# A convolution turned around, x loaded in three layouts, and gate and up of the hidden layer in one PSUM bank

## The chip, the cores and the metric

The kernel runs on the 8 cores of one Trainium2 chip. Each core works on 4 of the 32 samples; the cores exchange nothing. The metric is the device time of the slowest core in microseconds: 98.68 us before, the median of 3 runs (98.57 to 98.97).

## What is computed

x is 32 samples of 64 channels and 1,024 positions. The reference, cut to what matters:

```
out = conv1d(x, weight, 9 taps, pad 4, 4 groups) + (c @ c_weight.T)[:, :, None] + bias[None, :, None]
lin(x, wq, A, B) = x @ tile(wq, (1, 4)).T + 0.5 * (x @ A.T) @ B.T
x = x + lin(silu(lin(out, w1q, a1, b1)) * lin(out, w3q, a3, b3), w2q, a2, b2)
att = softmax(MLP(embedding));  y = (att-mixed 64x64 weights) @ x + (att-mixed bias)
scores = softmax(y @ router.T + b);  keep the top 8
x = x + y * sum(kept) + kept @ expert_bias
```

## The kernel before

A core has 256 rows (4 samples of 64 channels) and calls them tokens. Since the weights of the hidden layer repeat four times along their 1,024 inputs, the kernel first adds the four quarters of x (fold on VectorE, to 264 columns with the padding), convolves the sum once, and works from then on with 256 inputs instead of 1,024.

The front on TensorE (calls from line 946 on): warm-up matmuls (keep_warm); turn_x transposes x in 16 tiles, and ScalarE keeps them as xT (keep_xT); conv multiplies the filter taps, as stationary operand, with the folded x in two shifted copies (xs2), 10 matmuls of 256 columns for each pair of samples; conv_out adds the context; turn_conv transposes the result so that positions lie on partitions, and round_xs and low_xs split it into a rounded part and a rest (xsH, xsL).

The LoRA term of the hidden layer does not go through the folded convolution. products multiplies xT with shifted LoRA vectors, products_by_row turns that, VectorE copies it into y2 (four copies), lora_conv applies the taps, VectorE makes zrep, turn_z transposes it, ScalarE rounds it (round_z), VectorE makes zT.

The hidden layer is done in 11 iterations. An iteration has two units of 128 hidden rows and for each a gate and an up part: four quarters (layer(i, q, ...)), each six matmuls of 256 columns (lo x hi, hi x hi, hi x lo, for two tiles of inputs). Its weights come by one DMA, ScalarE rounds them (split_w, wH), VectorE subtracts (split_w, wL). lora adds the rank-4 term with four matmuls of 12 rows, one in each 32-row quadrant of the array. Before, each quarter has its own bank and two iterations are in flight (bank). ScalarE applies Silu to the gate part (gates, line 402), VectorE multiplies by the up part (hidden, line 540), and every four units VectorE folds them (fold_h), ScalarE rounds and VectorE splits them. In the order written out by hand iterations 0 and 1 stand between the steps of the LoRA chain; from iteration 2 on the order is wait for wL, wait for the products two iterations back, lora, four quarters.

Then follow the z2 matmuls (line 855), the second layer (lines 867 to 877), the residual (line 557), the mixing of the second block on GpSimd (lines 332 to 341), the mix_turned matmuls (line 890), the router and the output.

SyncE issues all loads but one in a fixed order, on one queue: x, w of iteration 0 in halves, pack A, the LoRA vectors (ashT), w of 1, the LoRA rows, w of 2 and 3, a2n and so on. ScalarE issues pack B.

## Time and profile before

| | |
|---|---|
| median of 3 runs | 98.68 us |
| the profiled execution | 99.08 us |
| its span on the slowest core (5) | 97.3 us |
| spans of all cores | 95.8 to 97.3 us |
| TensorE busy | 90.3 us (93%) |
| VectorE busy | 62.6 us (64%) |
| ScalarE busy | 47.6 us (49%) |
| GpSimd busy | 11.7 us (12%) |
| moved by DMA | 13.80 MB, none of it a load after 46 us |

A share of busy time says little here by itself, since warm-up matmuls count as busy. Matmuls overlap: each has a duration of its own, and the distance between starts is what one costs. Times in rows of the timeline are from the start of the span.

### The profile page before, as it was taken

The page shows a single profiled execution, that of the slowest core. Times are in us where ns is not written, and L with a number is a line of the kernel's source. Part 1 is how long each engine was busy: PE and PEld are TensorE (multiplying, and loading weights), DVE is VectorE, ACT ScalarE, POOL GpSimd, SP SyncE. Part 2 cuts the span into 40 slices and gives each one's busy share as a digit, 9 for nine tenths or more (in the row PEclk, how much of TensorE's full clock was granted, in tenths as well). Part 3 has the DMA queues.
Part 4 walks back from the last instruction along what each step waited for, and adds up shares of the span by engine and source line. Part 5 has one row for each costly group of instructions (what it writes and reads, how often), then busy time and mean ns, then how long its engine had stood idle before and what let it go on. Part 6 is the DMA issues. An engine that isn't in the chain of part 4 may idle for free.

```text
span 97.3 us, 1906 instructions; the slowest of 8 cores (95.8 to 97.3 us)
## 1 busy us (share of the span) xinstructions
PE 90.3 (93%) x752; PEld 76.4 (79%) x752; DVE 62.6 (64%) x130; ACT 47.6 (49%) x92; POOL 11.7 (12%) x23
## 2 busy tenths in 40 slices
PE   5999999998699999999999999999999999999540
...
GB/s 30 303 170 256 250 274 229 401 364 303 310 293 357 325 333 320 325 327 54 0 7 0 0 0 0 0 0 7 0 0 0 0 0 0 0 0 113 109 3 213
DMA packets 5296, 13.80 MB, mean 142 GB/s; under 512 B 756, under 2 KB 1656, under 8 KB 5288
## 3 DMA queue, kind: packets, MB, share of 16 engines
...
HBM read 12.64 MB, written 1.05 MB: 141 GB/s over the span
## 4 chain that ended last, share of the span: by engine, by line
issue 44%; PE 15%; DMA 13%; SPq 11%; POOL 9%; DVE 3%; ACT 1%; DVEq 1%; POOLq 0%
DMA pc<-packC 13%; PE ps L890 4%; SPq L273 3%; POOL mixed L332 3%; SPq L280 3%; SPq L291 2%; POOL mixed L334 2%; POOL mixed L336 2%; PE ps L912 2%; PE ps L867 1%; PE ps L943 1%; POOL agg L339 1%; PE ps L869 1%; PE ps L868 1%; SPq L285 1%
## 5 line engine op out<-in xcount | busy, mean ns | idle before, releaser
L815 PE MATMUL ps<-xsH,wL 128*128 128x256 f32 x88 | 24.1, 296 | 0.0
L816 PE MATMUL ps<-xsH,wH 128*128 128x256 f32 x88 | 22.7, 280 | 0.0
L815 PEld LDWEIGHTS ps<-xsH,wL 128*128 128x128 f32 x88 | 16.5, 187 | 1.4
L821 PE MATMUL ps<-xsL,wH 128*128 128x256 f32 x88 | 17.5, 279 | 0.0
L816 PEld LDWEIGHTS ps<-xsH,wH 128*128 128x128 f32 x88 | 16.6, 188 | 0.0
L821 PEld LDWEIGHTS ps<-xsL,wH 128*128 128x128 f32 x88 | 13.5, 187 | 0.0
L402 ACT ACTIVATE hr<-ps 128x256 f32<-128x256 f32 x22 | 8.2, 382 | 9.6 <-PE ps L821 8.3
L524 DVE TENSOR_TENSOR wL<-wraw,wH 128x1024 fp32r<-128x1024 f32 x9 | 11.0, 1223 | 2.3 <-ACT wH L389 2.3
L427 ACT ACTIVATE flT<-ps 128x512 f32<-128x512 f32 (+1 forms) x5 | 2.5, 509 | 16.8 <-PE ps L890 16.7
L389 ACT ACTIVATE wH<-wraw 128x1024 fp32r<-128x1024 f32 x10 | 10.5, 1052 | 0.1
L739 PE MATMUL ps<-warm 128*128 128x128 bf16 x110 | 9.6, 265 | 1.0 <-POOL warm L315 1.0
L540 DVE TENSOR_TENSOR hr<-hr,ps 128x256 f32<-128x256 f32 x22 | 8.8, 418 | 2.5 <-PE ps L821 2.5
L739 PEld LDWEIGHTS ps<-warm 128*128 128x128 bf16 x110 | 9.2, 122 | 1.0 <-POOL warm L315 1.0
L867 PE MATMUL ps<-w2H,hsH 128*128 128x512 f32 x20 | 8.5, 424 | 0.0
L332 POOL TENSOR_TENSOR mixed<-pc,attB 128x520 f32<-128x520 f32 x2 | 3.0, 1480 | 45.3 <-issue 45.2
L869 PE MATMUL ps<-w2H,hsL 128*128 128x512 f32 x20 | 7.9, 396 | 0.0
L868 PE MATMUL ps<-w2L,hsH 128*128 128x512 f32 x20 | 7.9, 394 | 0.0
L407 ACT ACTIVATE w2H<-w2raw 128x1024 fp32r<-128x1024 f32 x6 | 6.3, 1049 | 0.0
L607 DVE TENSOR_TENSOR w2L<-w2raw,w2H 128x1024 fp32r<-128x1024 f32 x5 | 6.0, 1216 | 0.0
L867 PEld LDWEIGHTS ps<-w2H,hsH 128*128 128x128 f32 x20 | 3.8, 188 | 1.4 <-DVE hsL L552 0.4
L748 PE MATMUL ps<-xs,pb 128*64 128x256 f32 x40 | 4.8, 384 | 0.0
L807 PE MATMUL ps<-zT,BT 12*128 12x256 f32 x44 | 4.0, 370 | 0.7 <-DVE zT L659 0.7
...
## 6 DMA issues: line engine op xcount, KB each, us to landing
...
w2raw<-w SPq DMA_DIRECT2D x7, 512.0 KB, 19.0
...
pc<-packC SPq DMA_DIRECT2D x1, 596.0 KB, 12.3
...
```

The costliest lines, as they stand in the source:

```text
L389: act.activation(wH[:, i % WRING], wraw[:, i], ACT.Copy).then_inc(wH_ok, 1)
L402: act.activation(hr[:, 2 * i + e], ps[:, 4 * (i % 2) + 2 * e, 0:TOK], ACT.Silu).then_inc(gate_ok, 1)
L407: act.activation(to, w2raw[:, s], ACT.Copy).then_inc(w2H_ok, 1)
L524: dve.tensor_tensor(wL[:, i], wraw[:, i], wH[:, i % WRING].bitcast(F32), ALU.subtract).then_inc(wL_ok, 1)
L540: dve.tensor_tensor(hr[:, at], hr[:, at], ps[:, 4 * (i % 2) + 2 * e + 1, 0:TOK], ALU.mult).then_inc(h_ok, 1)
L739: pe.matmul(ps[:, bank, 0:P], warm[:], warm[:], start=True, stop=True)
L815: pe.matmul(bank(i, q), lo, xsH[:, f], start=(f == 0 and not last), stop=False)
L816: pe.matmul(bank(i, q), hi, xsH[:, f], start=False, stop=False)
L821: ins = pe.matmul(bank(i, q), wH[:, i % WRING, at:at + P], xsL[:, f], start=False, stop=(last and f == FT - 1))
L867: pe.matmul(to, hi, w2H[:, s, cols], start=(s == 0), stop=False)
L868: pe.matmul(to, hi, w2L[:, s, cols], start=False, stop=False)
L869: pe.matmul(to, lo, w2H[:, s, cols], start=False, stop=False)
```

## The change

x now comes from memory three times. As xh its even positions lie on partitions 0 to 63 and its odd ones on 64 to 127; folded, this is the stationary operand of conv, and the taps are the moving one, in two sets of 64 columns (twin; the second set is shifted by one tap and made by two ScalarE copies). The result comes out with positions on partitions, so turn_conv, conv_out and the shifted copies go; the context is put into the same banks ahead, by the context matmuls. As xT (1 MB) x comes transposed, so turn_x and keep_xT go. As xn (1 MB) it comes in natural layout, late, into x1, for the residual. The order of loads, of the work on the front, and of the LoRA chain changes: iteration 0 is now done ahead of products. Gate and up of a unit share a bank, so eight units, four iterations, are in flight, one semaphore (unit_ps) tells of both, and the LoRA matmuls of two iterations stand together. The inputs of a tile are now every second position, in the weights too.

```diff
--- before.py
+++ after.py
...
-WARM = 80
-WARM_TURN = 12
-PARTS_X = ((0, 2), (2, 3), (3, 4))
+WARM = 40
+WARM_EARLY = 40
...
+        def unit(at, m):
+
+            i, e = divmod(at, 2)
+            return ps[:, 2 * (i % AHEAD) + e, m * TOK:(m + 1) * TOK]
...
             def load_x(p):
-                for h, (a, b) in enumerate(PARTS_X):
-                    sp.dma_start(xq[:, p, a:b], xq_d[p][:, a:b]).then_inc(in_x[p][h], 16)
+                sp.dma_start(xh[:, 2 * p:2 * p + 2], xh_d[:, 2 * p:2 * p + 2]).then_inc(in_x[p], 16)
 
             load_x(0)
             load_x(1)
             for e in range(2):
                 sp.dma_start(wraw[:, 0, own_w(e)], w_d[0][:, own_w(e)]).then_inc((in_w_half, in_w[0])[e], 16)
-            sp.dma_start(pa[:], packA).then_inc(in_a, 16)
-            sp.dma_start(ashT[:], ash_d).then_inc(in_ash, 16)
             load_w(1)
             sp.wait_ge(zero_lora, 1)
             for q in range(NQD):
                 sp.dma_start(braw[q * QD:q * QD + TERMS * LR], b_d[q]).then_inc(in_lora, 16)
+            sp.dma_start(pa[:], packA).then_inc(in_a, 16)
+            sp.dma_start(ashT[:], ash_d).then_inc(in_ash, 16)
+            sp.dma_start(xT[:], xT_d).then_inc(in_xT, 16)
             load_w(2)
...
+            sp.wait_ge(w_done, 2)
+            for p in range(PAIRS):
+                sp.dma_start(x1[:, p], xn_d[p]).then_inc(in_xn, 16)
...
+            def twin_conv():
+
+                act.wait_ge(in_b, 16)
+                act.activation(twin[LOW:, 1], twin[0:LOW, 0], ACT.Copy).then_inc(twin_ok, 1)
+                act.activation(twin[0:LOW, 1, 1:], twin[LOW:, 0, 0:STEPS - 1], ACT.Copy).then_inc(twin_ok, 1)
...
-                    act.wait_ge(up_ps, 2 * (i - WRING) + 2)
+                    act.wait_ge(*((w_done, i - WRING + 1) if i < WRING + 2 else (unit_ps, 2 * (i - WRING) + 2)))
...
-                    act.wait_ge(gate_ps, 2 * i + e + 1)
-                    act.activation(hr[:, 2 * i + e], ps[:, 4 * (i % 2) + 2 * e, 0:TOK], ACT.Silu).then_inc(gate_ok, 1)
+                    act.wait_ge(unit_ps, 2 * i + e + 1)
+                    act.activation(hr[:, 2 * i + e], unit(2 * i + e, 0), ACT.Silu).then_inc(gate_ok, 1)
...
-            act.dma_start(pb[:], packB).then_inc(in_b, 16)
+            act.dma_start(pb[:, 0:NB], packB).then_inc(in_b, 16)
             act.wait_ge(ones_ok, 1)
             spark_of(0, ACT.Gelu)
-            shift(0)
-            keep_xT(0)
-            shift(1)
-            act.wait_ge(cb_ok, 2)
-            conv_out(0)
-            keep_xT(1)
+            twin_conv()
             act.wait_ge(in_w_half, 16)
             act.activation(wH[:, 0, own_w(0)], wraw[:, 0, own_w(0)], ACT.Copy).then_inc(wH_half, 1)
-            conv_out(1)
             round_xs(0)
-            hidden_cond(0)
             act.wait_ge(in_w[0], 16)
             act.activation(wH[:, 0, own_w(1)], wraw[:, 0, own_w(1)], ACT.Copy).then_inc(wH_ok, 1)
             round_xs(1)
+            split_w(1)
+            hidden_cond(0)
+            round_lora()
             hidden_cond(1)
             act.wait_ge(yT_ps, 1)
             act.activation(yst[:], ps[:, 6, 0:TOK], ACT.Copy).then_inc(yst_ok, 1)
             spark_of(2, ACT.Silu)
-            split_w(1)
-            round_lora()
+            split_w(2)
             round_z()
-            split_w(2)
             for i in range(UP):
...
+                own = slice(2 * p, 2 * p + 2)
+                dve.wait_ge(in_x[p], 16)
+                dve.tensor_tensor(half[:, own], xh[:, own, 0:2], xh[:, own, 2:FOLD], ALU.add).then_inc(folded, 1)
+                dve.wait_ge(folded, p + 1)
+                dve.tensor_tensor(xs[:, own], half[:, own, 0], half[:, own, 1], ALU.add).then_inc(xs_ok, 1)
...
+                dve.wait_ge(in_xn, 16 * (p + 1))
+                dve.tensor_tensor(x1[:, p, cols], ps[:, ffn_bank(p, cols.start // BANK), own], x1[:, p, cols], ALU.add).then_inc(x1_ok, 1)
...
+            dve.wait_ge(in_b, 16)
+            dve.tensor_copy(four[:], pb[0:NS, FB["four"]].rearrange("k (b m) -> k b m", m=1).to_broadcast([NS, NS, P])).then_inc(four_ok, 1)
+            dve.wait_ge(cbT_ps, 1)
+            dve.tensor_tensor(cbT[:], ps[0:NS, 3, 0:CH], B("bias", slice(0, NS)), ALU.add).then_inc(cbT_ok, 1)
             fold(0)
             fold(1)
-            dve.wait_ge(cb_ps, 1)
-            dve.tensor_scalar(cb4[:], ps[:, 2, F:F + PAIRS], B("cbias"), float(FOLD), ALU.add, ALU.mult).then_inc(cb_ok, 1)
-            dve.tensor_scalar(cbn[:], ps[:, 2, F:F + PAIRS], B("cbias"), None, ALU.add).then_inc(cb_ok, 1)
-            dve.wait_ge(in_ash, 16)
-            dve.tensor_reduce(partA[:], ashT[:, :, PAD:YC:TAPS].rearrange("p t r -> p r t"), AX.X, ALU.add).then_inc(partA_ok, 1)
             split_w_half(0, 0)
             low_xs(0)
             split_w_half(0, 1)
             low_xs(1)
+            split_w(1)
+            dve.wait_ge(cb_ps, 1)
+            dve.tensor_scalar(cbn[:], ps[:, 2, F:F + PAIRS], B("cbias"), None, ALU.add).then_inc(cb_ok, 1)
+            dve.wait_ge(bH_ok, 1)
+            dve.scalar_tensor_tensor(BT[:], bH[:].bitcast(F32), A("blo"), braw[:], ALU.mult, ALU.add).then_inc(BT_ok, 1)
+            dve.wait_ge(in_ash, 16)
+            dve.tensor_reduce(partA[:], ashT[:, :, PAD:YC:TAPS].rearrange("p t r -> p r t"), AX.X, ALU.add).then_inc(partA_ok, 1)
             dve.wait_ge(sumA_ps, 1)
...
-            split_w_half(1, 1)
-            dve.wait_ge(bH_ok, 1)
-            dve.scalar_tensor_tensor(BT[:], bH[:].bitcast(F32), A("blo"), braw[:], ALU.mult, ALU.add).then_inc(BT_ok, 1)
             dve.wait_ge(zhi_ok, 1)
...
+            def context(p):
+
+                for a in range(2):
+                    pe.matmul(sample_bank(p, a), four[:, 2 * p + a, :], cbT[:].rearrange("k (f o) -> k f o", f=1).to_broadcast([NS, 2, CH]),
+                              start=(a == 0), stop=False, skip_group_check=True)
+
+            def conv(p):
+                pe.wait_ge(xs_ok, p + 1)
+                for a in range(2):
+                    for j in range(STEPS):
+                        ins = pe.matmul(sample_bank(p, a), xs[:, 2 * p + a, j:j + P], twin[:, :, j, :], start=False, stop=(j == STEPS - 1),
+                                        skip_group_check=True)
+                ins.then_inc(conv_ps, 1)
...
+            def lora(i, m, e, last):
+
+                own = e + i % 2 * 2
+                k = slice(own * QD, own * QD + TERMS * LR)
+                ins = pe.matmul(unit(2 * i + e, m), BT[k, i // 2 * 2 + m, :], zT[k, :], start=(m == 0 and not last), stop=last,
+                                skip_group_check=True)
+                if last and m:
+                    ins.then_inc(unit_ps, 1)
...
+                if last and m:
+                    ins.then_inc(unit_ps, 1)
+                if q == NQD - 1 and not last:
+                    ins.then_inc(w_done, 1)
...
+            keep_warm(WARM_EARLY, 0)
             pe.wait_ge(in_b, 16)
-            turn_x(0)
-            conv(0, range(STEPS))
-
+            pe.matmul(ps[0:NS, 3, 0:CH], B("condT"), B("cwT"), start=True, stop=True).then_inc(cbT_ps, 1)
             cond = B("condT").rearrange("d (p a) -> d a p", a=2)
             for a in range(2):
                 ins = pe.matmul(ps[halves[a], 2, F:F + PAIRS], B("cwT"), cond[:, a], start=True, stop=True, skip_group_check=True)
             ins.then_inc(cb_ps, 1)
-            turn_x(1)
-            conv(1, range(STEPS))
-            turn_conv(0)
+            keep_warm(WARM, 0)
+            pe.wait_ge(cbT_ok, 1)
+            pe.wait_ge(four_ok, 1)
+            for p in range(PAIRS):
+                context(p)
+            pe.wait_ge(twin_ok, 3)
+            for p in range(PAIRS):
+                conv(p)
+            pe.wait_ge(wL_half, 1)
+            pe.wait_ge(xsH_ok, PAIRS)
+            layer(0, 0, False)
+            layer(0, 1, False)
+            pe.wait_ge(wL_ok, 1)
+            layer(0, 2, False)
             pe.wait_ge(in_a, 16)
-            pe.wait_ge(xT_ok, 2 * PAIRS)
             hidden_cond(0)
-            products(range(4))
-            turn_conv(1)
-            products(range(4, LT))
+            layer(0, 3, False)
+            products(range(LT))
             hidden_cond(1)
             pe.wait_ge(partA_ok, 1)
             pe.matmul(ps[:, 5, 32:32 + LR], ones[:], partA[:], start=True, stop=True).then_inc(sumA_ps, 1)
+            pe.wait_ge(wL_ok, 2)
+            layer(1, 0, False)
+            products_by_row()
             attention()
-            pe.wait_ge(xsH_ok, PAIRS)
-            pe.wait_ge(wL_half, 1)
-
-            layer(0, 0, False)
-            products_by_row()
-            layer(0, 1, False)
+            layer(1, 1, False)
             lora_conv()
-            pe.wait_ge(wL_ok, 1)
-            layer(0, 2, False)
+            layer(1, 2, False)
             turn_z()
-            layer(0, 3, False)
+            layer(1, 3, False)
             pe.wait_ge(attl_ok, 1)
-            pe.wait_ge(wL_half, 2)
-            layer(1, 0, False)
             pe.wait_ge(sumA_ok, 1)
+            pe.wait_ge(wL_ok, 3)
+            for q in range(2):
+                layer(2, q, False)
             pe.wait_ge(BT_ok, 1)
             pe.wait_ge(zT_ok, 1)
-            lora(0, True)
-            lora(1, True, range(1))
-            lora(1, False, range(1, NQD))
-            for q in range(1, NQD):
-                if q == 2:
-                    pe.wait_ge(wL_ok, 2)
-                layer(1, q, True)
-            for i in range(2, UP):
+            for i in range(2):
+                for m in range(2):
+                    for e in range(2):
+                        lora(i, m, e, True)
+            for m in range(2):
+                lora(2, m, 0, True)
+                lora(2, m, 1, False)
+                for e in range(2):
+                    lora(3, m, e, False)
+            for q in range(2, NQD):
+                layer(2, q, True)
+            pe.wait_ge(wL_ok, 4)
+            for q in range(NQD):
+                layer(3, q, True)
+            for i in range(AHEAD, UP):
+                if i % 2 == 0:
+                    both = range(i, min(i + 2, UP))
+                    pe.wait_ge(h_ok, 2 * (both.stop - AHEAD))
+                    for m in range(2):
+                        for ahead in both:
+                            for e in range(2):
+                                lora(ahead, m, e, False)
                 pe.wait_ge(wL_ok, i + 1)
-                pe.wait_ge(h_ok, 2 * (i - 1))
-                lora(i, False)
                 for q in range(NQD):
                     layer(i, q, True)
```

TensorE, the front up to iteration 1, before. pb holds the taps (L748) or the identity (L759, L766), pa the MLP weights.

```order
L739 MATMUL ps<-warm 128x128 x80
L759 MATMUL ps<-pb,xq 128x128 x6
L748 MATMUL ps<-xs_76,pb 64x256 x10
...
L766 MATMUL ps<-pb,cs 128x128 x2
L774 MATMUL ps<-xT,ashT 64x256 x4
L829 MATMUL ps<-h1T,pa 128x4
L968 MATMUL ps<-partA,ones 128x4
L835 MATMUL ps<-pa,h2T 4x8
L836 MATMUL ps<-pa,ones 4x8
L815 MATMUL ps<-xsH,wL 128x256
```

The same place now; L735 is the convolution, L744 the products, L803 the MLP.

```order
L728 MATMUL ps<-cbT,four 128x128 x4
L735 MATMUL ps<-pb,xs 128x128 x20
L786 MATMUL ps<-xsH,wL 128x256
...
L803 MATMUL ps<-pb,pa 128x4
...
L744 MATMUL ps<-xT,ashT 64x256 x8
L803 MATMUL ps<-h1T,pa 128x4
L948 MATMUL ps<-partA,ones 128x4
L786 MATMUL ps<-xsH,wL 128x256
...
L752 MATMUL ps<-pa,yst 128x36 x2
L809 MATMUL ps<-pa,h2T 4x8
```

The products moved from ahead of the first hidden matmul to behind all four quarters of iteration 0.

VectorE from the end of the LoRA chain to iteration 3, before and then now.

```order
L652 SCALAR_TENSOR_TENSOR zrep<-ps,cbz 128x128 x2
L532 TENSOR_TENSOR wL<-wraw,wH 128x512
L657 SCALAR_TENSOR_TENSOR BT<-bH,pa,braw 128x1408
L659 SCALAR_TENSOR_TENSOR zT<-zhi,pa,ps 128x256
L524 TENSOR_TENSOR wL<-wraw,wH 128x1024
L540 TENSOR_TENSOR hr<-hr,ps 128x256 x2
```

```order
L512 TENSOR_TENSOR wL<-wraw,wH 128x1024
L608 TENSOR_SCALAR cbn<-ps,pb 128x2
L610 SCALAR_TENSOR_TENSOR BT<-bH,pa,braw 128x1536
L612 TENSOR_REDUCE partA<-ashT 128x4
...
L639 SCALAR_TENSOR_TENSOR zrep<-ps,cbz 128x128 x2
L643 SCALAR_TENSOR_TENSOR zT<-zhi,pa,ps 128x256
L512 TENSOR_TENSOR wL<-wraw,wH 128x1024
L524 TENSOR_TENSOR hr<-hr,ps 128x256 x2
L651 TENSOR_TENSOR remsum<-hr 128x256
L512 TENSOR_TENSOR wL<-wraw,wH 128x1024
```

BT moved ahead of partA and so ahead of the sum that TensorE's line 948 needs; the wL behind zT is that of iteration 2 in both, but TensorE now stands before it with iterations 0 and 1 done.

SyncE's queue, before and then now; each row is a DMA with partitions x elements of 4 bytes.

```order
L280 DMA xq<-xq 128x264 x2
L285 DMA wraw<-w 128x512 x2
L286 DMA pa<-packA 128x315
L287 DMA ashT<-ash 128x512
L273 DMA wraw<-w 128x1024
L291 DMA braw<-lora 12x1408 x4
L273 DMA wraw<-w 128x1024 x2
L294 DMA a2n<-a 128x44
```

```order
L288 DMA xh<-xh 128x1056 x2
L293 DMA wraw<-w 128x512 x2
L282 DMA wraw<-w 128x1024
L297 DMA braw<-lora 12x1536 x4
L298 DMA pa<-packA 128x443
L299 DMA ashT<-ash 128x512
L300 DMA xT<-xT 128x2048
L282 DMA wraw<-w 128x1024 x2
L303 DMA a2n<-a 128x44
```

w of iteration 1 and the LoRA rows moved ahead of pack A and ashT, and xT stands ahead of w of iterations 2 and 3.

## Rows read from the trace of the kernel before

**Rows 1.** The page: the span, and busy time of each engine

```profile
span 97.3 us, 1906 instructions; the slowest of 8 cores (95.8 to 97.3 us)
PE 90.3 (93%) x752; PEld 76.4 (79%) x752; DVE 62.6 (64%) x130; ACT 47.6 (49%) x92; POOL 11.7 (12%) x23
```

**Rows 2.** The timeline of core 5, TensorE's front: start us, duration us, instruction, count

```profile
1.00 7.44 PE L739 MATMUL ps<-warm 128*128 128x128 bf16 x80 [1.00 <-POOL warm L315]
...
10.59 2.39 PE L748 MATMUL ps<-xs,pb 128*64 128x256 f32 x20
...
16.80 1.08 PE L774 MATMUL ps<-xT,ashT 128*64 128x256 f32 x8
...
20.18 0.39 PE L815 MATMUL ps<-xsH,wL 128*128 128x256 f32 x1
```

**Rows 3.** The timeline, TensorE: iterations 9 and 10 to the z matmuls

```profile
53.16 0.38 PE L815 MATMUL ps<-xsH,wL 128*128 128x256 f32 x1
53.38 0.28 PE L816 MATMUL ps<-xsH,wH 128*128 128x256 f32 x1
...
55.86 0.40 PE L821 MATMUL ps<-xsL,wH 128*128 128x256 f32 x2
56.18 0.39 PE L807 MATMUL ps<-zT,BT 12*128 12x256 f32 x4
56.51 0.38 PE L815 MATMUL ps<-xsH,wL 128*128 128x256 f32 x1
...
59.53 2.37 PE L855 MATMUL ps<-hr,a2T 128*32 128x256 f32 x40
```

**Rows 4.** Half microseconds, warm-up matmuls alone: stretch, busy (x touched), granted clock

```profile
4.50:5.00 0.50, 0.50 (x7) 0.50 (x6) 1.00 1.10 256
...
7.50:8.00 0.50, 0.50 (x13) 0.50 (x11) 1.00 0.91 304
```

**Rows 5.** The timeline, TensorE: eight fp32 matmuls of 128 columns, two instructions each

```profile
76.55 2.05 PE L890 MATMUL ps<-agg,x 128*128 128x128 f32 x16
```

**Rows 6.** The timeline from 21 to 28 us: the LoRA chain and the first group of eight

```profile
21.56 0.22 DVE L642 COPY y<-ps 64x72 f32<-64x72 f32 x1 [0.76 <-PE ps L782]
...
22.62 0.76 PE L789 MATMUL ps<-y,pb 128*64 128x8 f32 x20 [0.30 <-DVE y L646]
...
24.12 0.38 PE L797 MATMUL ps<-pb,zrep 128*128 128x128 f32 x2
...
24.54 0.39 ACT L397 ACTIVATE zhi<-ps 128x256 fp32r<-128x256 f32 x1 [0.65 <-PE ps L797]
...
26.65 0.51 PE L807 MATMUL ps<-zT,BT 12*128 12x256 f32 x8 [0.73 <-DVE zT L659]
...
27.04 0.66 ACT L402 ACTIVATE hr<-ps 128x256 f32<-128x256 f32 x2 [1.17 <-PE ps L807]
27.09 0.39 PE L815 MATMUL ps<-xsH,wL 128*128 128x256 f32 x1
```

**Rows 7.** Groups by line: busy us, mean ns of one, idle before

```profile
L524 DVE TENSOR_TENSOR wL<-wraw,wH 128x1024 fp32r<-128x1024 f32 x9 | 11.0, 1223 | 2.3 <-ACT wH L389 2.3
L389 ACT ACTIVATE wH<-wraw 128x1024 fp32r<-128x1024 f32 x10 | 10.5, 1052 | 0.1
...
L657 DVE SCALAR_TENSOR_TENSOR BT<-bH,pa,braw 128x1408 fp32r<-128x1408 f32 x1 | 1.7, 1679 | 0.0
...
L393 ACT ACTIVATE bH<-braw 128x1408 fp32r<-128x1408 f32 x1 | 1.4, 1363 | 0.0
```

**Rows 8.** The timeline, VectorE: the score behind GpSimd's mixing

```profile
75.42 0.48 DVE L713 SCALAR_TENSOR_TENSOR score<-ps,agb,pc 128x64 f32<-128x64 f32 x2 [1.39 <-POOL agb L341]
```

**Rows 9.** The timeline, GpSimd: its copy of a2n, on core 5 and core 2

```profile
19.76 0.77 POOL L324 COPY a2T<-a2n 128x704 f32<-128x704 f32 x1 [17.01 <-DMA a2n<-a]
...
20.98 0.77 POOL L324 COPY a2T<-a2n 128x704 f32<-128x704 f32 x1 [18.23 <-DMA a2n<-a]
```

**Rows 10.** The page: GB/s moved in each of 40 slices of 2.43 us

```profile
GB/s 30 303 170 256 250 274 229 401 364 303 310 293 357 325 333 320 325 327 54 0 7 0 0 0 0 0 0 7 0 0 0 0 0 0 0 0 113 109 3 213
```

185 lines of the change are left out of this document (62 added, 123 removed).

## The prediction

> **What bounds the kernel now.** I read the page first: span 97.3 us of an execution of 99.08 us, so 1.78 us lie outside the span, and TensorE is busy for 93% of it [rows 1]. Next the timeline of TensorE on the slowest core. It shows where that work is useful: 80 warm-up matmuls start at 1.00, the first convolution at 10.59, the products with the LoRA vectors at 16.80, and the first matmul of the hidden layer only at 20.18 [rows 2]. From there to the last iteration TensorE hardly rests: matmuls of 256 columns start every 0.118 us (53.38 to 55.86, 21 steps), so 24 of them cost 2.83 us, yet an iteration takes 3.35 us (53.16 to 56.51) [rows 3]. The missing 0.52 us is the group of four LoRA matmuls and the two changes into and out of it. Behind the last iteration (59.53 [rows 3]) come work that the change leaves in order, and the end. So two things are open to a gain: how early iteration 4 can start, and what an iteration costs.
>
> Iteration 4 begins before at 59.53 - 3.02 - 6 x 3.35 = 36.4 (3.02 is 56.51 to 59.53 [rows 3]).
>
> **The front.** The change drops 16 transposes of x, 24 warm-up matmuls, the shifted copies and the four turns of the convolution; warm-up is 40 + 40. Warm-up matmuls run at two paces. Seven touch a half microsecond at 4.5 and thirteen at 7.5, at a granted clock of 1.00 in both [rows 4]; less the straddling ones, that is about 107 and 56 ns for 128 columns, the 1.2 and the 2.4 GHz level. All 80, with three small fp32 matmuls between, are through at about 8.5. The context matmuls and the turned convolution are 24 fp32 matmuls, each two instructions of 128 columns as the 8 of L890 are: 2.05 us for 16, 0.128 each [rows 5]. 48 x 0.128 = 6.1 us, done at 14.6. x sums come by then (the second half of x lands by 9.5 before and its fold costs 1.2 us), so they are covered; if x were late, the convolution would move with it, but a later wait takes up to 3 us of that. With 0.4 us of rounding the hidden layer starts at 15.1, five microseconds earlier than 20.18. The three quarters that need nothing else, the first MLP matmul and the fourth quarter end near 18.2.
>
> Then TensorE meets a new wait: the products now read xT as loaded, and stand in order in front of iteration 1. I call the landing of xT L and follow the chain from there.
> - 16 product instructions at 1.08 per 8 [rows 2] overlap to 2.0, and two pairs of small matmuls: L + 2.5.
> - Quarter 0 of iteration 1 (6 x 0.118 = 0.71), products by row and attention (0.7), quarter 1: L + 4.6.
> - The four copies of y on VectorE (21.56 to 22.62 [rows 6], 1.06) can only start after attention's result, about L + 4.1, so the LoRA convolution waits until L + 5.2: a gap of 0.5. It takes 0.7, quarter 2 another 0.7, the turn of z starts at L + 6.65.
> - From that start to its rounding is 0.42 (24.12 to 24.54), the rounding 0.39 [rows 6], zT 0.4, and only behind it on VectorE stands the subtraction that makes wL of iteration 2, 1.22 [rows 7]: L + 9.1. TensorE finished quarter 3 at L + 7.6. A gap of 1.45.
> - Two quarters to L + 10.5, then 16 LoRA matmuls. Eight took 0.44 (26.65 to 27.09), and the first gate began 0.39 after the first of them [rows 6]. The gates of iteration 0 end at L + 11.8, then ScalarE rounds w of iteration 3 (1.05) and VectorE subtracts (1.22) [rows 7]: L + 14.0. TensorE has done the other two quarters by L + 13.0: a gap of 1.0. This is late now because gate and product of iteration 0 stand ahead of that subtraction.
> - Iteration 3 (2.83) and a group of eight: iteration 4 starts at L + 17.4.
>
> For ScalarE and VectorE I followed the same list to iteration 10. Per iteration ScalarE has two roundings of 1.05 [rows 7], gates of 0.66 [rows 6] and half a rounding of h, about 3.0 us, VectorE a subtraction, two products and half a fold, about 2.8. An iteration costs TensorE 3.15 from now on, so both keep ahead and the wait on products two iterations back is free.
>
> **The iterations.** LoRA matmuls now come in groups of eight for two iterations: seven iterations hold two groups of eight and one of four. A group of eight costs 0.52 + 0.11 (0.44 less 0.33, which is 56.18 to 56.51 [rows 3, 6]) = 0.63. Iteration 4 to the first z matmul is 7 x 2.83 + 2 x 0.63 + 0.52 + 0.19 (3.02 less 2.83) = 21.8 us, against 23.1 before: 1.3 us gained. That gate waits for its up part too delays the last gate by 0.7, but fold and z of the last units come two slots later, so it is hidden; its cover is the 2.4 us of z matmuls.
>
> From 59.53 to the end are 37.8 us, unchanged if all shift together. The candidate to stay behind is the GpSimd mixing, which VectorE's score waits for 1.39 us at 75.42 [rows 8]. It hangs on the attention matmul of TensorE and shifts too. The xn loads come behind all weights and end near 50, 25 us before the residual reads them: nothing, and a reason for harm only if the whole queue slips by that. The reads of x1 in place are as long as those of xq. Costs of zero besides: the two copies that build the second filter set (ScalarE idles then), the ones on four partitions, the bank numbers.
>
> Sum: span = L + 17.4 + 21.8 + 37.8 = L + 77.0, time = L + 78.8.
>
> **L.** xT is not in the profile. Behind 4,098 KB of the queues (pack B included) it takes the place that a2n had behind 4,062 KB; a2n is seen as its GpSimd copy starts, 19.76 on core 5 and 20.98 on core 2 [rows 9], 20.3 in the mean of eight. That is the upper bound, 21.0. The lower bound is where xT stops to matter: the first MLP matmul waits for pack A, about 17, then ScalarE's rounding of the LoRA rows (1.36 x 1536/1408 = 1.49) and VectorE's BT (1.68 gives 1.83) [rows 7] stand ahead of the sum that TensorE waits for, at 20.7, as if L were 18.4. Between them I take 19.5 on the slowest core. The rows of x are 4,224 bytes instead of 1,056 and 2,112, and while x came in, in the third slice of 2.43 us, the transfers moved 170 GB/s between 303 and 256 [rows 10]. Filling that hole to 280 moves 0.27 MB, worth 0.9 us; four issues of SyncE fewer stand ahead of the weights, and I count 0.6 for them. Result: **98.3 us**, 0.8 below the profiled execution and 0.4 below the median of 98.68.
>
> The Trainium skill (DMA: Bandwidth & Descriptors, Bandwidth) measures 341 GB/s for one 1 MB transfer and wants transfers of at least that size. By its rate, 4.2 MB take 12.3 us and xT would land near 15, so L would be at its floor and the time 97.2; the rows above say 19.8 to 21.0 for such a place in the queue, and I go by them.
>
> **Rivals.**
> 1. xT comes so early that VectorE's BT bounds (L at 18.4 or less). For it: wider rows, earlier issues. Against it: 229 to 274 GB/s in every slice from 7.3 to 17 us [rows 10], the ones with 4,096-byte rows too. Time 97.2.
> 2. Slower than before: xT arrives late, at 20.9 or beyond, since it is one more megabyte ahead of TensorE's in-order queue. Products, y, z and with them iteration 2 all stand behind it. Time 99.7 at 20.9; it decides against the kernel of before from L = 19.9 (median) and is outside the 0.5% from 20.4. For it: core 2's 20.98; the slowest of eight cores counts.
> 3. The clock. TensorE now idles 1.3 us for xT, then 0.5, 1.45 and 1.0, where before its longest pause there was 0.7 and the granted clock stayed 1.00. If it fell to the 1.2 GHz level over some 6 us of work behind the pauses, 3 us are added: 101.5. Against it: the pauses are parted by dense work. The Trainium skill (TensorE: Matmul & The Clock Gate, HAM oscillation) warns of just such waits on transfers between bursts; no stretch of this trace shows a fall from a wait.
> 4. The layout does not give the early start: the convolution waits for x, or the groups of eight do not run side by side. Then 0.5 to 1.3 us of the gain go: 98.8 to 99.6.
>
> **How the numbers follow.** The forecast has 0.47, rival 1 0.23, rival 2 0.18, rival 3 0.04, rival 4 0.08. A measurement of this kernel tells about 0.5% from no change, 98.2 to 99.2. The forecast's own range is 97.8 to 98.9 (L 19.0 to 20.1); its lower part and rival 1 make faster 0.42; the rest of it and half of rival 4 make same 0.31; the others slower 0.27. Eight in ten: 97.0 to 99.7.
>
> **What would show it.** First hidden matmul near 15; a pause ahead of the products that ends with DMA xT, near 19.5; iteration 4 at 36.9; 6.3 us for two iterations; the first z matmul near 58.7. It is wrong if the products start at once, if the pauses before iterations 2 and 3 are missing, if iterations still cost 3.35, or if granted clock or matmul spacing show the slow level.

## The result, and the profile after

The changed kernel takes **109.64 us** (109.13 to 110.46, four runs) against 98.81 for the kernel before in the same series (98.57 to 98.97): ratio 1.108, interval 1.102 to 1.114, slower. The forecast was 98.3 with 97.0 to 99.7. (Medians in this document are of all runs; ratios and intervals leave out the slow ones, in which one die took over 1% longer than the other at a lower clock or which lay over 1.5% above the fastest of their kernel, so a run in which a core's clock falls can be among those left out.) The loss is 11 us, and the place where it arises is seen as soon as the cores are put side by side. This is the view of spans and mean granted clock by core, of the profiled execution (109.35 us):

```profile
core 0: 96.7 us, clock 1.000
core 1: 99.6 us, clock 0.968
core 2: 107.6 us, clock 0.885
core 3: 98.1 us, clock 0.985
core 4: 100.7 us, clock 0.982
core 5: 96.3 us, clock 0.988
core 6: 100.8 us, clock 0.991
core 7: 97.1 us, clock 0.985
```

All eight cores run the same instructions. Three of them (0, 5, 7) have spans of 96.3 to 97.1, where the kernel before had 95.8 to 97.3 [rows 1]. One has 107.6, and it has the lowest clock. In each of the four runs one or two cores are at 107 to 109 us with a clock near 0.886, and it is not always the same core. The time of a kernel on eight cores is that of its slowest core.

The page of the slowest core, core 2, begins so (compare [rows 1, 10]):

```profile
span 107.6 us, 1791 instructions; the slowest of 8 cores (96.3 to 107.6 us)
...
PE 95.0 (88%) x718; PEld 83.1 (77%) x718; DVE 60.5 (56%) x124; ACT 44.5 (41%) x86; POOL 11.8 (11%) x23
...
PEclk9995555599985557999999999999999999999998
...
GB/s 25 212 253 344 231 314 355 320 329 293 330 355 332 353 335 349 337 320 131 6 0 3 0 0 6 0 0 0 0 0 0 0 6 0 0 0 42 153 0 195
```

TensorE has 34 instructions fewer and is busy 4.7 us longer. The row of the clock says why: two stretches of fives, TensorE at its 1.2 GHz level. The first covers most of the convolution. The timeline of TensorE on core 2 shows what was ahead of it:

```profile
1.00 4.00 PE L723 MATMUL ps<-warm 128*128 128x128 bf16 x40 [1.00 <-POOL warm L327]
8.48 0.37 PE L923 MATMUL ps<-pb 128*4 128x64 f32 x2 [3.48 <-DMA pb<-packB]
...
9.10 4.45 PE L723 MATMUL ps<-warm 128*128 128x128 bf16 x40
13.48 2.07 PE L728 MATMUL ps<-cbT,four 4*128 4x128 f32 x8
15.48 7.56 PE L735 MATMUL ps<-pb,xs 128*128 128x128 f32 x40
23.61 0.35 PE L786 MATMUL ps<-xsH,wL 128*128 128x256 f32 x1 [0.56 <-ACT xsH L385]
```

And the same on core 5, the least disturbed one:

```profile
1.00 4.45 PE L723 MATMUL ps<-warm 128*128 128x128 bf16 x40 [1.00 <-POOL warm L327]
6.26 0.28 PE L923 MATMUL ps<-pb 128*4 128x64 f32 x2 [0.81 <-DMA pb<-packB]
...
10.10 4.73 PE L735 MATMUL ps<-pb,xs 128*128 128x128 f32 x40
15.39 0.36 PE L786 MATMUL ps<-xsH,wL 128*128 128x256 f32 x1 [0.56 <-ACT xsH L385]
...
19.52 1.95 PE L744 MATMUL ps<-xT,ashT 128*64 128x256 f32 x16 [0.86 <-DMA xT<-xT]
...
28.69 0.36 PE L786 MATMUL ps<-xsH,wL 128*128 128x256 f32 x1 [1.50 <-DVE wL L512]
...
30.27 0.75 PE L774 MATMUL ps<-zT,BT 12*128 12x256 f32 x16
...
33.72 0.38 PE L786 MATMUL ps<-xsH,wL 128*128 128x256 f32 x1 [1.09 <-DVE wL L512]
...
36.74 0.51 PE L774 MATMUL ps<-zT,BT 12*128 12x256 f32 x8
...
58.66 2.37 PE L829 MATMUL ps<-hr,a2T 128*32 128x256 f32 x40
```

The 40 early warm-up matmuls end at 5.0 on core 2. Then TensorE waits for pack B: until 8.48 there, until 6.26 on core 5. In the eight cores this pause is 1.54, 3.15, 3.48, 1.20, 3.10, 0.81, 3.14 and 1.57 us. On the cores with over 3 us (1, 2, 4, 6) the work behind it starts late and part of it runs at the slow level: first hidden matmul at 18.7, 23.6, 19.0 and 20.0, against 15.4 to 17.1 on the others. The same 40 instructions of the convolution take 7.56 us on core 2 and 4.73 on core 5.

The wait and the slow level can be told apart. From the end of the wait for pack B to the first hidden matmul TensorE has the same work on every core. It took 9.13 to 9.14 us on cores 0, 5 and 7, 10.50 to 10.63 on cores 1, 3 and 4, 11.39 on core 6 and 15.13 on core 2. A second profiled execution of the change (g0_after_again, below) has 9.13 to 9.14 behind waits of 1.09 to 1.52 us and 10.8 to 13.6 behind waits of 2.38 to 3.61. So a late pack B by itself only shifts this work; with one exception (core 3, 10.50 behind a wait of 1.20) it is the longer waits behind which the work itself is slower.

The windows of core 2 (stretch, length, busy time and instructions touched of PE, PEld, DVE, ACT and POOL, granted clock, DMA share, GB/s):

```profile
5.00:7.50 2.50, 0.00 (x0) 0.00 (x0) 0.00 (x0) 0.00 (x0) 0.00 (x0) 1.00 0.90 246
7.50:10.00 2.50, 1.52 (x15) 1.29 (x16) 1.49 (x4) 0.89 (x2) 0.00 (x0) 0.56 0.99 314
10.00:15.00 5.00, 5.00 (x41) 4.80 (x39) 1.94 (x4) 0.63 (x1) 0.00 (x0) 0.50 1.03 255
15.00:20.00 5.00, 5.00 (x24) 4.78 (x24) 0.00 (x0) 0.00 (x0) 0.00 (x0) 0.50 1.00 364
...
32.50:40.00 7.50, 6.56 (x44) 6.05 (x44) 2.33 (x5) 0.38 (x1) 0.00 (x0) 0.50 1.02 344
```

The clock did not come back when TensorE had work again: it read 0.50 from 10 to 20 us although TensorE was busy in all of it. A second stretch of 10 us follows from 31.7 on, behind a pause of only 0.69 us. In the two stretches (about 13.7 and 10.2 us) TensorE was busy for 12.9 and 9.3 us at half speed, which is 11.1 us more than the same work at full speed. Core 2's span is 11.3 us over core 5's, but not all of that is the clock: pack B ended its wait 2.2 us later on core 2, the way from there to the first hidden matmul took 6.0 us longer, up to the products 0.9 shorter (no wait for xT was left), and the rest 4.0 longer. So the clock cost about 10 us and the later landing the rest.

### The profile page after: what moved, and what is told of

Read it like the earlier page. It is cut to its first block, busy times and chain, and to the rows that moved or that the text cites. A ratio compares the mean times of both kernels' runs of the same rounds, so it can differ in the third digit from the quotient of the medians.

```text
span 107.6 us, 1791 instructions; the slowest of 8 cores (96.3 to 107.6 us)
## 1 busy us (share of the span) xinstructions
PE 95.0 (88%) x718; PEld 83.1 (77%) x718; DVE 60.5 (56%) x124; ACT 44.5 (41%) x86; POOL 11.8 (11%) x23
## 4 chain that ended last, share of the span: by engine, by line
issue 46%; DMA 15%; PE 14%; SPq 10%; POOL 8%; DVE 2%; ACT 1%; DVEq 1%; POOLq 0%
DMA pc<-packC 15%; PE ps L864 4%; SPq L282 3%; POOL mixed L344 3%; POOL mixed L346 2%; SPq L297 2%; POOL mixed L348 2%; PE ps L886 2%; SPq L293 2%; PE ps L841 1%; PE ps L917 1%; POOL agg L351 1%; PE ps L843 1%; PE ps L842 1%; PE ps L874 1%
## 5 line engine op out<-in xcount | busy, mean ns | idle before, releaser
L786 PE MATMUL ps<-xsH,wL 128*128 128x256 f32 x88 | 25.4, 309 | 2.6 <-DVE wL L512 2.0
L787 PE MATMUL ps<-xsH,wH 128*128 128x256 f32 x88 | 24.0, 293 | 0.0
L786 PEld LDWEIGHTS ps<-xsH,wL 128*128 128x128 f32 x88 | 17.7, 202 | 4.0 <-issue 1.9
L792 PE MATMUL ps<-xsL,wH 128*128 128x256 f32 x88 | 18.5, 293 | 0.0
L787 PEld LDWEIGHTS ps<-xsH,wH 128*128 128x128 f32 x88 | 17.9, 204 | 0.0
L792 PEld LDWEIGHTS ps<-xsL,wH 128*128 128x128 f32 x88 | 14.5, 204 | 0.0
L512 DVE TENSOR_TENSOR wL<-wraw,wH 128x1024 fp32r<-128x1024 f32 x10 | 12.2, 1221 | 1.1 <-ACT wH L391 1.0
L735 PE MATMUL ps<-pb,xs 128*128 128x128 f32 x40 | 7.6, 377 | 0.0
L735 PEld LDWEIGHTS ps<-pb,xs 128*128 128x128 f32 x40 | 7.4, 289 | 0.2 <-issue 0.2
L584 DVE TENSOR_TENSOR xsL<-ps,xsH 128x256 fp32r<-128x256 f32 x2 | 0.8, 424 | 10.2 <-ACT xsH L385 10.2
## 6 DMA issues: line engine op xcount, KB each, us to landing
w2raw<-w SPq DMA_DIRECT2D x7, 512.0 KB, 19.1
x<-xn SPq DMA_DIRECT2D x2, 512.0 KB, 10.8
```

The lines of the kernel that those rows point to most:

```text
L512: dve.tensor_tensor(wL[:, i], wraw[:, i], wH[:, i % WRING].bitcast(F32), ALU.subtract).then_inc(wL_ok, 1)
L735: ins = pe.matmul(sample_bank(p, a), xs[:, 2 * p + a, j:j + P], twin[:, :, j, :], start=False, stop=(j == STEPS - 1), skip_group_check=True)
L786: pe.matmul(to, lo, xsH[:, f], start=(f == 0 and m == 0 and not last), stop=False, skip_group_check=True)
L787: pe.matmul(to, hi, xsH[:, f], start=False, stop=False, skip_group_check=True)
L792: ins = pe.matmul(to, wH[:, i % WRING, at:at + P], xsL[:, f], start=False, stop=(last and f == FT - 1), skip_group_check=True)
```

## The experiments

My first theory was that the late pack B is the cause: pause, fall of the clock. The rivals were that later pauses or the work itself bring the fall, and that late data costs the time with the clock as a by-product. Four kernels ran first. Each ratio here is to the kernel before on the same chip.

**e1_warm80.** All 80 warm-up matmuls stand ahead of the wait for pack B.

```diff
-WARM = 40
-WARM_EARLY = 40
+WARM = 0
+WARM_EARLY = 80
```

> The changed kernel with all 80 warm-up matmuls ahead of the wait for pack B (before: 40 ahead of it, 40 behind). Theory 1 (TensorE runs out of its 40 warm-up matmuls at about 5.0 us, stands for 0.8 to 3.5 us until pack B has landed at 6.2 to 8.6, and on some cores its granted clock then falls to 0.5, the 1.2 GHz level, while the convolution runs): the 80 end at 7.5 to 8.5, the pause before pack B is under 1 us on every core, no core has a stretch at 0.5 before 20 us, the convolution takes about 4.7 us on all, the first hidden matmul starts at 15.4 to 16.2 everywhere, and the time is 97 to 99 us. Theory 2 (the fall has another cause: the pauses of 0.7 to 1.5 us around the LoRA products and the first iterations, or the amount of work itself): the first fall stays on one or two cores, and the time stays at 107 to 110. Theory 3 (the lateness of x and pack B in itself costs the time, the clock is a by-product): the time falls by the 40 matmuls' 4 us at most on no core, and stays over 105.

**e2_pb_first.** Pack B goes as the first transfer on SyncE's queue.

```diff
-            act.dma_start(pb[:, 0:NB], packB).then_inc(in_b, 16)
...
+            sp.dma_start(pb[:, 0:NB], packB).then_inc(in_b, 16)
             load_x(0)
             load_x(1)
```

> The changed kernel with pack B as the first transfer on SyncE's queue, ahead of x, instead of on ScalarE's queue beside it; warm-ups 40 + 40 as in the change. Theory 1: pack B lands at 3.5 to 5 us on every core, as in the kernel before (4.43 on core 5); TensorE pauses under 0.7 us after its 40 early warm-ups, no core falls to 0.5 before 20 us, and x lands a fraction of a microsecond later, behind the remaining 40 warm-ups. Time 97 to 99 us. Theory 2 (the fall comes from later pauses or from the work): 107 to 110, with the first fall still there. If pack B lands late here as well (over 6 us), what holds it up is not its place beside x in the queues but the descriptor writing or the fabric as a whole, and the time stays near 107.

**e4_warm60.** A dose between (60 ahead, 20 behind).

```diff
-WARM = 40
-WARM_EARLY = 40
+WARM = 20
+WARM_EARLY = 60
```

> The changed kernel with 60 warm-up matmuls ahead of the wait for pack B and 20 behind it: a dose between the change (40 and 40) and all 80 ahead. Theory 1: the 60 end at 6.0 to 6.8 us, so the longest pause is 1.7 to 2.6 us (pack B at 8.2 to 8.6 on the late cores) instead of 3.5; either no core falls, and the time is 97 to 99, or a single one falls for a part of the convolution, and the time is 99 to 103. The rivals expect what the change shows, 107 to 110, since the number of warm-ups ahead should not matter to them.

Measured: 107.17, 107.54 and 106.11 us, beside 100.05 for the kernel before on that chip. The first theory gave 97 to 99 for the first two, and 97 to 103 for the third, and missed all three. The step that it describes did go: with pack B first, it lands 2.8 to 3.2 us after its issue instead of 5.5 to 7.8, no core pauses for it, and no granted clock is under 1.00 before 20 us. But the convolution then ends early and TensorE stands in front of the next transfer. In the profiled executions four cores of e1_warm80 and four of e2_pb_first fall at 20 to 25 us (two more of e1_warm80, 1 and 3, already at 10 to 12, behind waits of 1.34 and 1.64 us for pack B). Core 4 of e1_warm80, 105.7 us, in the timeline of TensorE:

```profile
17.33 0.39 PE L803 MATMUL ps<-pb,pa 128*128 128x4 f32 x2 [0.79 <-DMA pa<-packA]
...
20.57 2.88 PE L744 MATMUL ps<-xT,ashT 128*64 128x256 f32 x16 [2.05 <-DMA xT<-xT]
```

and in its windows:

```profile
22.00:24.00 2.00, 2.00 (x11) 1.12 (x8) 0.00 (x0) 0.00 (x0) 0.00 (x0) 0.50 0.96 309
24.00:40.00 16.00, 15.06 (x94) 13.95 (x95) 5.70 (x16) 5.86 (x12) 0.77 (x1) 0.50 1.00 333
```

That is the wait of the forecast's third rival, at its place, with 20 us at half clock behind it instead of the 6 that it assumed. The length of one pause does not decide. Core 0 of e1_warm80 fell with no wait for xT at all, behind one of 0.59 us. In e2_pb_first the waits for xT were 1.96, 2.10, 2.07, 2.01, 3.24, 0.97, 2.23 and 2.07 us on cores 0 to 7, and cores 1, 2, 4 and 7 fell while 0, 3, 5 and 6 did not, though core 6 waited longer than three of those that fell. What parts the two groups in this execution is the wait for pack A some 3 us ahead of that for xT: cores 1, 2 and 7 had one of 0.77, 0.49 and 1.20 us, and with it 2.87, 2.56 and 3.27 us of standing still (core 4 had 3.24 for xT alone), while the four that did not fall had 0.97 to 2.23 in all. It does not hold everywhere: core 7 of e1_warm80 fell with 2.11. In the profiled execution of e4_warm60 (104.89 us) cores 5 and 6 fell early, behind pauses of 2.61 and 1.77 for pack B, and no core fell at xT, though core 4 waited 2.08 us there.

**e3_before_wide.** Why is pack B late? The kernel before, with x in the change's wide rows.

```diff
-                for h, (a, b) in enumerate(PARTS_X):
-                    sp.dma_start(xq[:, p, a:b], xq_d[p][:, a:b]).then_inc(in_x[p][h], 16)
+                sp.dma_start(xq[:, p], xq_d[p]).then_inc(in_x[p][0], 16)
```

> The kernel BEFORE the change with x loaded as the change loads it: one transfer for each pair of positions in rows of 4,224 bytes, instead of three with rows of 1,056 and 2,112 bytes. It asks why pack B lands late after the change. Theory 1a (the wide rows of x on SyncE's queue hold back the 1,828-byte rows of pack B on ScalarE's): pack B lands at 6 to 8.5 us instead of 4.4, but the 80 warm-up matmuls that the kernel before has ahead of it last till 7.3 to 8.5, so TensorE pauses little, and the time stays within 0.7% of before (98.1 to 99.5). Rival 1b (pack B is late because the change moves more bytes in all, x in three layouts): pack B lands at 4.4 as before and the time is the same. If a core does fall to the 1.2 GHz level, it should be one whose pack B lands over 2 us after the warm-ups' end.

Measured: 99.77, ratio 0.999 (0.993 to 1.004). From issue to landing, pack B took 4.6, 6.0, 4.2, 5.5, 5.2, 3.7, 4.0 and 6.0 us on cores 0 to 7 of the kernel before, a mean of 4.9. With the wide rows it was 5.2 to 7.0, mean 6.2; with the change 5.5 to 7.8, mean 6.7. So the wide rows of x on one queue account for 1.3 of the 1.8 us, and rival 1b falls. It costs the kernel before nothing that shows, since its 80 warm-up matmuls cover all of it but 0.41 and 0.64 us on two cores.

The theory was now widened to: what costs the time is any stretch in which TensorE stands still early on, whatever it waits for. Four kernels tested that on another chip, the change itself among them.

**g0_after_again.** The changed kernel, unedited (no diff).

> The changed kernel as it is, on the chip that runs the next three, as their measure. In the first four experiments TensorE's granted clock fell in a second place as well: where it waited 2.0 to 2.1 us for xT at 18.5 to 20.8 us; and on all eight cores it read 0.81 from about 42 to 60 us, which the first run of the change had not shown. If the 0.81 belongs to the chip that they ran on, it is here too should this be that chip, and the time is 109 to 112; if it belongs to the edits (80 warm-ups, pack B first), it is not here and the time is 107.5 to 110.5.

Measured: 110.08 (105.65 to 110.39), ratio 1.070 (1.063 to 1.078) from two runs. All eight cores of its profiled run show 0.81 for 7 to 15 us from 46 to 49 us on, so the edits of the first four kernels are not needed for that level. Of it more below.

**g1_fill.** Pack B first, 80 warm-ups, and dummy matmuls in the two waits.

```diff
+            keep_warm(14, 3)
             pe.wait_ge(in_a, 16)
             hidden_cond(0)
             layer(0, 3, False)
+            keep_warm(36, 3)
             products(range(LT))
```

> The changed kernel with pack B first on SyncE's queue, 80 warm-up matmuls ahead of it, and dummy matmuls (14 ahead of the wait for pack A, 36 ahead of the products, 128 columns of zeros each) where TensorE paused 0.8 and 2.1 us. Nothing else is moved, and no data comes earlier. Theory 1' (what costs the time is that TensorE stands still, first for pack B, then for pack A and xT, and that its clock then falls to 0.5 for 3 to 20 us): no core shows a stretch at 0.5 before 85 us, every core's first LoRA product of sixteen starts at 30 to 32.5 us, and the time is 97.5 to 100.5 though 50 matmuls more are done. Theory 2 (the fall comes of the wL pauses of 1.5 and 1.1 us, or of the work): falls at 28 to 40 us stay, 105 to 108. Theory 3 (the lateness of the data costs it, and the clock is a by-product): about the 107 of the two kernels this one is put together from.

Measured: 102.23, ratio 1.033 (1.027 to 1.039). This is the run that decides. Against e2_pb_first nothing arrives earlier and 50 matmuls more are done, yet it is 5 us faster than that kernel was on the other chip (102.23 / 98.94 = 1.033 against 107.54 / 100.05 = 1.075). Against the change on its own chip it is 8 us faster by the medians and 3 to 4% by the ratios (1.070 and 1.033). No core falls at 20 to 40 us. One does fall earlier, against the expectation: core 2, behind a wait of 0.70 us for x, reads 0.50 for about 3 us in 10 to 15 us. The three rows are of TensorE's timeline on core 0: no wait is left in front of the products.

```profile
16.59 0.95 PE L723 MATMUL ps<-warm 128*128 128x128 bf16 x14
...
18.35 2.18 PE L723 MATMUL ps<-warm 128*128 128x128 bf16 x36
20.46 1.95 PE L744 MATMUL ps<-xT,ashT 128*64 128x256 f32 x16
```

The theory that late data itself costs the time expected 107 and falls; so does the one that blames the 1.5 and 1.1 us pauses for weights, which are still in it (1.49 and 1.09 on core 0). The 102.23 is over the expected 97.5 to 100.5, and these windows of core 0 show a part of the difference: by my estimate the 0.81 is worth 0.19 x 12.5 = 2.4 us.

```profile
20.00:40.00 20.00, 17.14 (x172) 14.95 (x170) 12.37 (x27) 10.99 (x23) 0.77 (x1) 1.00 1.00 329
40.00:45.00 5.00, 5.00 (x48) 4.73 (x47) 4.93 (x11) 4.31 (x8) 0.00 (x0) 0.96 1.01 342
45.00:57.50 12.50, 12.50 (x99) 12.21 (x99) 11.09 (x21) 8.89 (x16) 0.00 (x0) 0.81 0.32 117
```

**g2_before_warm40.** The kernel before with 40 warm-up matmuls.

```diff
-WARM = 80
+WARM = 40
```

> The kernel BEFORE the change with 40 warm-up matmuls instead of 80, and nothing else: the shortage of dummy work put into a kernel that has none of the change's other parts. Its pack B lands at 4.4 us, when 40 warm-ups end at about 5.0; x lands after that, so TensorE stands in front of x for 1 to 3 us. Theory 1': one or more cores fall to 0.5 in the convolution (8 to 14 us) or, if the pause goes up to xT, later; time 101 to 108. Theory 2 (the fall belongs to the changed kernel's work, turned convolution or four iterations in flight): no fall, and the time is 97 to 99, since the 80 were not all needed.

Measured: 98.79, ratio 0.992 (0.988 to 0.997). The mechanism is there, in a kernel with no other part of the change, but small: core 3 waits 2.04 us for pack B, falls to 0.50 for about 3 us and has a span of 97.2. The others have 94.1 to 95.2, but for 96.7 on core 5, which waited 1.27 us for pack B and had 0.81 for 7 us (core 4 had that 0.81 too, with a span of 95.0). I had expected 101 to 108 or, by the rival, no fall; both missed, though the rival's time of 97 to 99 came out. The last 40 warm-up matmuls of the kernel before are not needed on a core that finds pack B there, and a fall here ends soon.

**g3_move.** Real work instead of dummies, moved into the waits, and the weight splits of iterations 2 and 3 moved ahead.

```diff
+            pe.wait_ge(wL_ok, 2)
+            layer(1, 0, False)
+            layer(1, 1, False)
             products(range(LT))
...
             pe.wait_ge(wL_ok, 3)
-            for q in range(2):
-                layer(2, q, False)
+            layer(2, 0, False)
+            turn_z()
+            layer(2, 1, False)
...
+            split_w(3)
             for i in range(UP):
```

> The changed kernel with pack B first, 80 warm-ups, and real work where it waited: both first quarters of iteration 1 go ahead of the products (their 2.3 us cover the wait for xT), z is turned between the quarters of iteration 2, and both engines split the weights of iterations 2 and 3 ahead of z and of the iterations (the pauses of 1.50 and 1.09 us). Theory 1': no pause over 1 us after 8 us, so no core falls to 0.5; the first of sixteen LoRA products starts at 29 to 30, iteration 4's at 35 to 36 instead of 37.25, and the time is 94.5 to 97: faster than both kernels. If pack A or xT is still waited for by over 1 us, single cores fall, and it is 100 to 106. If the clock falls though TensorE has no such pause, theory 1' is wrong.

Measured: 100.19, ratio 1.009 (1.006 to 1.012), over the expected 94.5 to 97. Iteration 4 starts near 35 as expected, but all cores have a stretch at 0.81, and cores 0, 3, 4 and 5 fall for about 3.4 us at 25 to 31 us. No pause over 1 us stands ahead of that fall, so my condition "over 1 us" was wrong (the four that kept their clock, 1, 2, 6 and 7, are the ones that waited longest for xT: 1.00, 0.75, 1.71 and 0.64). The windows of core 3:

```profile
25.00:27.50 2.50, 1.64 (x27) 1.58 (x26) 1.71 (x3) 0.03 (x1) 0.00 (x0) 0.88 0.94 317
27.50:30.00 2.50, 2.50 (x21) 2.28 (x23) 1.01 (x2) 1.33 (x2) 0.00 (x0) 0.50 0.95 313
```

TensorE was idle there in two pauses of 0.27 and 0.86 us around 20 narrow matmuls (8 columns). The third set took these away, on a third chip.

**i1_noidle.** The LoRA convolution between the quarters of iteration 2, whose weights are split ahead of y; its last two quarters ahead of the LoRA products. The diff is against g3_move.

```diff
-            lora_conv()
...
             layer(2, 0, False)
-            turn_z()
+            lora_conv()
             layer(2, 1, False)
+            turn_z()
+            layer(2, 2, False)
+            layer(2, 3, False)
```

> g3_move once more, with the small pauses that it kept between 23 and 28 us covered too: both engines split iteration 2's weights ahead of the y copies, the LoRA convolution stands between quarters 0 and 1 of iteration 2, and its quarters 2 and 3 go ahead of the sixteen LoRA products, behind the turn of z. In g3_move four cores fell to 0.5 for about 5 us at 25 to 31 us, after pauses of 0.27 and 0.86 around the 20 narrow products. Theory 1' (the fall needs a stretch with little TensorE work, a pause or narrow products): no core falls before 85 us, and the time is 98 to 99.5 if all cores still show 0.81 for 12 us in the middle, 96 to 97.5 if they do not. If the falls at 25 to 31 us stay with pauses of under 0.3 us left, pauses are not what brings them.

Measured: **98.47**, ratio 0.993 (0.991 to 0.996). It is 0.7% faster than the kernel before, and some 10% under the change by the ratios. No core falls before 85 us in the profiled run, and this chip shows no 0.81. By core:

```profile
core 0: 95.7 us, clock 0.991
core 1: 95.3 us, clock 1.000
core 2: 96.3 us, clock 0.985
core 3: 95.2 us, clock 0.999
core 4: 95.7 us, clock 0.994
core 5: 96.3 us, clock 1.000
core 6: 96.7 us, clock 0.995
core 7: 95.4 us, clock 0.987
```

It is not safe, though: one of its six runs took 105.13 us, with two cores at 102 and a clock of 0.88, and one 101.22. Waits of 0.6 to 1.7 us remain (pack A, xT, weights), which may be what costs it; those two runs have no trace that would show it. The expected 96 to 97.5 was too low by a microsecond: TensorE's timeline on core 1 has waits of 0.59 (xT) and 0.56, 0.57 and 0.93 (weights).

**i2_noidle_warm50.** i1_noidle with 50 warm-ups.

```diff
-WARM_EARLY = 80
+WARM_EARLY = 50
```

> i1_noidle with 50 warm-up matmuls instead of 80. It asks of two things at once, which the windows tell apart. The start: 50 end at about 5.5 to 6, x comes in at 7 to 8.8, so TensorE pauses 1 to 2.5 us ahead of the convolution; by theory 1' some cores fall at 8 to 13 us and the time is 99 to 103. The 0.81 stretch: if it depends on how much TensorE did early on (30 warm-ups fewer), it is shorter or gone; if on the dense iterations themselves, it is as in i1_noidle.

Measured: 98.83, ratio 0.999 (0.996 to 1.002). Six cores fall at 8 to 15 us, behind waits for x of 0.46 to 2.61 us (core 4 the longest; core 5 waited 1.29 and did not fall), but for 3 to 7 us only, and what they lose is nearly what the earlier start gives. The question about 0.81 got no answer, as i1_noidle had none on that chip either.

**i3_rests.** One-row dummy matmuls in the iterations from 4 on, to see whether the dense work brings the 0.81.

```diff
                 for q in range(NQD):
+                    e, m = divmod(q, 2)
+                    for _ in range(2):
+                        pe.matmul(unit(2 * i + e, m)[0:1, 0:P], warm[0:1, 0:1], warm[0:1, :], start=False, stop=False, ...)
                     layer(i, q, True)
```

> i1_noidle with eight one-row dummy matmuls of 128 columns in each of iterations 4 and up (zeros added to the sums), two ahead of each quarter: some 0.47 us of nearly idle array an iteration, which is what the kernel before has there in its separate LoRA products. The granted clock of 0.81 on all cores from about 42 to 58 us was there in every run of the changed kernels on two chips, and hardly in the kernel before. Theory P (the dense iterations themselves bring it, as a limit on what the array draws): the stretch at 0.81 shortens or goes, and the time is equal to i1_noidle's or at most 2 us longer though 64 matmuls (3.8 us) are added. Theory Q (something else brings it): the stretch stays as it is and the time is 3 to 4 us over i1_noidle's.

Measured: 117.8 (112.3 to 118.9). It could not answer its question, since its chip shows no 0.81 without the rests. Two things came out instead. The 56 small matmuls (I had counted 64) cost 11 us, not 3.8 (below), and besides two early falls (cores 3 and 5, at 10 us) cores 2 and 5 fell to 0.50 for some 17 to 20 us from 38 to 40 on, though TensorE had not stopped for longer than 0.93 us since 25.

**k1_before_pb_first.** The kernel before, 40 warm-ups, pack B first.

```diff
-WARM = 80
+WARM = 40
...
-            act.dma_start(pb[:], packB).then_inc(in_b, 16)
...
+            sp.dma_start(pb[:], packB).then_inc(in_b, 16)
             load_x(0)
```

> The kernel BEFORE with 40 warm-up matmuls and pack B as the first transfer on SyncE's queue. With 40 alone (g2_before_warm40) seven of eight cores were 1.7 us earlier than before and one or two, whose pack B was waited for over 2 us, fell to 0.5 and lost that again: 98.8. Theory 1': with pack B first (3.0 us to land) the 40 end after it, x's first third is there soon after, no pause is over 1 us, no core falls, and the time is 96.5 to 97.7, under both kernels. If x's own landing now leaves a pause of over 2 us, single cores fall and it is 98 to 99.5. Rival: the 80 warm-ups are needed in themselves, whatever the pauses; then several cores fall and the time is over 99.

Measured: **98.32**, ratio 0.991 (0.989 to 0.994), no core with a fall before 90 us and no run over 99.25. It is over the 96.5 to 97.7 that I expected, since x becomes the next thing to wait for (0.65, 0.48 and 0.58 us on core 0), and on core 7 ashT (1.48). Of all kernels tried it has the lowest median, level with i1_noidle within the intervals, and it is the steadier one. The rival (80 warm-ups are needed in themselves) falls.

## Why the prediction was wrong

**The step that failed** is in the front: "All 80, with three small fp32 matmuls between, are through at about 8.5". It put the three matmuls that need pack B between two halves of the warm-up and gave their wait no price. The landing of pack B had no term in the sum, although the change put the wait for it at 5.0 us where it had stood behind 80 warm-ups, at about 8.4. It was there to read: in the kernel before pack B took up to 6.0 us from its issue, and the changed rows of x were known. Priced by that alone (landing at 4.4 to 6.7, warm-up done at about 5), TensorE would have stood for up to 1.7 us; measured are 0.8 to 3.5. The wait alone is small beside the miss: what made it dear is the clock behind it.

**The second half of the miss** is the price and the chance of rival 3, the clock. It had 0.04, 101.5 us and "Against it: the pauses are parted by dense work". The change measured 109.64, and on the slowest core the clock cost about 10 us, in two stretches of 13.7 and 10 us where I had put 6 us of work and 3 us of price. Dense work behind a pause did not protect: TensorE was busy for 12.9 and 9.3 us of the two stretches. The pause that the rival named (for xT) was not the one that struck in the change, where pack B's took its place on four of eight cores (core 2 had no wait for xT left); it struck in e1_warm80 and e2_pb_first, when pack B's pause was gone. The trace of before "shows no fall from a wait" because it has no wait over 0.8 us behind the warm-up, which is no evidence that a longer one is harmless. The Trainium skill (TensorE: Matmul & The Clock Gate, HAM oscillation) describes how waits for transfers between bursts of matmuls throttle the clock again. The runs agree with it in the main: with the waits filled by dummy work the ratio to the kernel before fell from 1.075 (e2_pb_first, 107.54 us) to 1.033 (g1_fill, 102.23 us, another chip). They do not agree in every case, as the falls behind pauses of under a microsecond show (g3_move, i3_rests).

**The slowest of eight.** But for L, the figures of the forecast were for one typical core. A fall that meets one or two of eight cores decided each of the four runs.

**What held**, on core 5, where the clock stayed up:
- Hidden layer at 15.1: 15.39, though with a wait of 0.81 us for pack B that the sum did not have. L = 19.5: 19.52 (L was forecast for the slowest core).
- Gap ahead of iteration 2's weights 1.45: 1.50. Ahead of iteration 3's 1.0: 1.09.
- Iteration 4 was to start at L + 17.4 = 36.9: its first quarter starts at 37.19, behind the group of eight at 36.74.
- Two iterations 6.3: 6.09, 6.29 and 6.08 (36.74, 42.83, 49.12 and 55.20 are the starts of the groups).
- L of 19.5, not 15: the Trainium skill's rate for transfers of 1 MB (DMA: Bandwidth & Descriptors, Bandwidth) had, as an estimate, put xT near 15; the products that waited for it began at 19.1 to 23.2 in the kernels tried, as the rows of the queue had said.
- First z matmul 58.7: 58.66. Span L + 77.0 = 96.5: 96.3, which with the 1.78 outside it gives 98.1 us.

The chain from L on held to within 0.4 us; what was missing stood ahead of it. That the last two figures fit to 0.2 us is in part luck: iteration 4 started 0.3 us late and the iterations took 0.3 us less than the 21.8. The pause for y was put at 0.5 and is 0.28.

Even an undisturbed core gains next to nothing. Core 5 has 96.3 us, and it is the fastest of the changed kernel's; the kernel before has 95.8 to 97.3 on its eight cores, with 97.3 on core 5 [rows 1]. Five microseconds of early start are given back to waits for xT (0.86), y (0.28) and weights (1.50 and 1.09), and to the rest of the chain that hangs on L.

Rivals 1 and 2 did not occur on core 5; on core 2 the products began at 26.8, for the clock and not for a late xT. But the wait that rival 1 describes, for the sum that stands behind BT on VectorE, is on all the other seven cores, with 0.38 to 1.25 us, also where xT came no earlier than forecast. On core 7:

```profile
22.33 0.39 PE L948 MATMUL ps<-partA,ones 128*128 128x4 f32 x2 [0.60 <-DVE partA L612]
```

**What stays open.** Why of two cores with the same pause one falls and the other does not, and why a stretch lasts 3 us in one place and 20 in another: i3_rests and g3_move show falls that the length of one pause does not foretell. That filling the waits removes the long falls is shown by g1_fill, and in both profiled executions of the change the slow work stands, with the one exception named, behind the long waits. That every fall needs a wait is not shown. And the 0.81: it was on all cores of the changed kernel and its variants on two chips, on none on the two others. The kernel before had it on two cores with 40 warm-ups (g2_before_warm40) and on none with wide rows (e3_before_wide), on one of these chips each. What part of the change brings it there was not settled; no kernel without single parts of the change was run on such a chip.
